# A graph network's second layer: counts as stationary operand, stored counts staged, six gathered tiles in every pair

## The chip, the cores and the metric

One core of one Trainium2 chip. The metric is the device time of one execution in microseconds (us), the median of the runs shown. Engines by the names of the profile: PE is TensorE (matmuls), PEld its weight loads, DVE VectorE, ACT ScalarE, POOL GpSimd (here it issues the gathers), SP the engine that issues the other transfers.

## The reference, cut to what matters

12500 nodes with 32 features, 200000 edges sorted by destination `dst`. Both layers normalise the node features, clip at zero, send something along the edges, and add it up at the destinations. The second layer is the plain one:

```python
h = jnp.maximum(_layernorm(x, axis=-1), 0.0)
neigh = jax.ops.segment_sum(h[src], dst, num_segments=12500)
x = x + (1.0 + eps) * h + neigh
```

The first layer (a small network per edge, and products of its weights with the source's features) comes before it and takes most of the time.

## The kernel before

**Tiles.** Nodes lie as 128 partitions x 98 slots (node = partition x 98 + slot). Edges are cut into tiles of 128, 16 tiles make a pair, and there are 98 pairs. `h` is kept as three bf16 parts that add up to the float32 value: `h_split`, 128 x 98 x 96, and also as `table_2` in DRAM.

**Two ways to sum.** In the second layer an even pair *gathers* its first 6 tiles and an odd pair its first 7 (`GATHERS`): POOL fetches the 128 source rows of a tile by one indirect transfer (L569), DVE makes a one-hot matrix of the destinations within a window of 128 nodes (`one_hot`, L1498), and PE multiplies the two (`window_sums`, L832). The other 10 or 9 tiles are *counted*, without any gather. Their edges are sorted, so each tile has at most 12 destinations (`SPAN`). For a tile, DVE makes two one-hot matrices (`keyed`): `is_part` (128 edges x 128 partitions, L1514) and `is_key` (128 edges x 99 slots x 12 destinations, 1188 columns, L1516). PE multiplies them in three matmuls of 396 columns (L1022), which gives, for every partition, slot and destination, how many edges of the tile go that way. ACT copies these counts from PSUM to SBUF as bf16 (`counts_out`, L775). When all tiles of a pair are there, PE adds up `h` times counts over the 98 slots (`counted_sums`, L990): per slot one matmul with the 96 feature columns of `h_split` stationary and the counts of all tiles moving, 12 columns from each of 10 or 9 tiles (120 or 108), read in runs of 12. The result has features on partitions and must be turned: ACT copies it out (`counted_out`, L757), PE transposes it (`turned`, L1002), ACT copies it again (`turned_out`, L764). One matmul with a small one-hot matrix, `place`, then puts the sums into the window (`counted_window`, L1008), and DVE adds both windows to the accumulator (L1530, L1536).

**Stored counts.** Four of a pair's counted tiles (`PRE`, from pair 2 on) are counted already during the first layer (`pre_keyed` L1402 and L1410, `pre_counts` L913), staged by ACT (`staging`, L688) and written to DRAM (`pre_table`). In the second layer SP loads them back (`pre_in`, L472), 1188 KB in one transfer, straight into the tiles' place in `counts`. So an even pair counts 6 tiles in the second layer and an odd one 5 (`ONLINE`); pairs 0 and 1 count all theirs, 10 and 9.

**Order.** Each engine runs its own list in order and waits on semaphores. During pair i, PE goes tile by tile: three count matmuls for pair i, then a fifth (or a fourth) of the 98 sums for pair i-1, whose counts are complete; near the end the gathered window of pair i and the counted window of pair i-2. `counts` has two buffers, for even and odd pairs; counts leave PSUM through two sets of three banks; the keys have four buffers, and DVE is two tiles ahead. The sums have one PSUM tile, which ACT empties before the next pair's sums. POOL gathers pair after pair, two buffers. SP loads the list of sources for the next gather, then the stored counts of the pair, behind a wait for the sums that last used that buffer. The loop runs over two pairs at a time, from pair 4 on.

Of the kernel before, what the change touches and what calls it, by code (L numbers as in the profile page):

```python
# [29 lines left out]
I32 = mybir.dt.int32  # L30
BF16 = mybir.dt.bfloat16
# [4 lines left out]
P = 128  # L36
# [37 lines left out]
FEW, GATHERED = 6, 7  # L74
CTILES = 2 * TILES - FEW
# [5 lines left out]
FIRST_PRE = 2  # L81
SPOTS = (2, 2, 2, 2, 2, 2)
# [3 lines left out]
GATHERS = (FEW, GATHERED)  # L86
SKIP = [n - FEW for n in GATHERS]
ONLINE = [CTILES - PRE - n for n in SKIP]
WHOLE = [CTILES - n for n in SKIP]
PEELED = 4  # L90
# [6 lines left out]
def online_tiles(i, u):  # L97
    return range(SKIP[u] if isinstance(i, int) and i < FIRST_PRE else SKIP[u] + PRE, CTILES)


def online_before(i, half, u):
    if isinstance(i, int) and i < FIRST_PRE:
        return WHOLE[0] * u
    return sum(ONLINE) * half + (sum(WHOLE) - sum(ONLINE) + ONLINE[0] * u)


def windows_at(i, u):
    return len(online_tiles(i, u)) - 3


def keys_at(u, k):
    return (2 * u + k) % KEYED


def bank_at(i, u, k):
    return (k - 1 if u and k > windows_at(i, u) else k) % 2


def piece(i, u, k):
    steps = len(online_tiles(i, u)) - 1  # L120
    return range(SLOTS * (k - 1) // steps, SLOTS * k // steps)


def build(nc, x, src, src_gathered, dst_gathered, src_counted, dst_counted, dst_groups, dst_tiles, edge_t, sh, w1, b1, w2, b2, si0, si1, eps, out):
# [6 lines left out]
    with ctx:  # L131
# [6 lines left out]
        def sem(name):  # L138
# [6 lines left out]
        space_nodes = sb("space_nodes", [P, 2 * SLOTS * D])  # L145
        space_edges = sb("space_edges", [P, max(CTILES * COUNTED // 2, 5120)])
        h_nm = by_node(space_nodes[:, 0:SLOTS * D])
        scratch = by_node(space_nodes[:, SLOTS * D:])
        counts = [space[:, 0:CTILES * COUNTED // 2].bitcast(BF16)
                  .rearrange("p (t s n) -> p t s n", t=CTILES, n=SPAN)  # L150
# [5 lines left out]
                  .rearrange("p (t n) -> p t n", t=PRE) for u in range(2)]  # L156
# [40 lines left out]
        dst_i = sb("dst_i", [P, GROUPS * TILES], I32)  # L197
        neg_loc = sb("neg_loc", [P, GROUPS * TILES])
# [6 lines left out]
        iota_part = sb("iota_part", [P, P], F16)  # L205
        iota_key = sb("iota_key", [P, COUNTED], F16)
# [6 lines left out]
        def in_keys(*shape):  # L213
# [7 lines left out]
        counted_t = [sb(f"counted_t{u}", [SPLIT, SPREAD]) for u in range(2)]  # L221
# [22 lines left out]
        onehot_2 = [oh[:, :, :].rearrange("p t n -> p (t n)")[:, 0:n * WIN // 2].bitcast(BF16)  # L244
                    .rearrange("p (t n) -> p t n", n=WIN) for oh, n in zip(onehot, GATHERS)]
# [18 lines left out]
                      onehot[0][:, :, :].rearrange("p t n -> p (t n)")[:, FEW * WIN // 2:TILES * WIN]  # L264
# [24 lines left out]
        counted_ps = last_bank[0:SPLIT, 0:SPREAD]  # L289
        turned_ps = win_bank[0:SPREAD, 2 * WIN:2 * WIN + SPLIT]  # L290
# [60 lines left out]
        s_pre_in = [sem(f"s_pre_in{u}") for u in range(2)]  # L351
# [25 lines left out]
        s_counted_t = sem("s_counted_t")  # L377
        s_turned = sem("s_turned")
# [9 lines left out]
        def _(sp):  # L388
# [46 lines left out]
            def pre_out(i, u):  # L435

                sp.wait_ge(s_pre_staged, ROUNDS * (i - FIRST_PRE + 1))
                sp.dma_start(pre_table[i, :, :], staged[u][:, :, :].rearrange("p t n -> p (t n)"))\
                  .then_inc(s_pre_out, 16)
# [18 lines left out]
            sp.dma_start(dst_i[:, 0:PAIRS * GATHERED], dst_gathered).then_inc(s_gathered_in, 16)  # L458
# [5 lines left out]
            def idx_in(i, u, gathers):  # L464

                sp.wait_ge(s_z[1][u], 16 * GATHERS[u] * gathers)
# [1213 lines left out]
```

## Time and profile before

| | |
|---|---|
| three runs | 3003.83, 3004.86, 3006.68 us; median 3004.86 |
| profiled execution | 3007.67 us, of which its span 3005.9 |
| PE busy | 2471.8 us, 82% |
| PEld busy | 1875.5 us, 62% |
| DVE busy | 2573.1 us, 86% |
| ACT busy | 2421.0 us, 81% |
| POOL busy | 2225.5 us, 74% |
| mean granted TensorE clock | 0.976 of 2.4 GHz |

The page cuts the span into 40 slices of 75 us and gives each engine's busy share in tenths:

```profile
PE   5677777777777777777777778775899999999998
DVE  8999999999999999999999999998666666666665
```

The rows are to be read from left to right: the first 28 or so slices are the first layer, where DVE is busy nine tenths and more; then come the second normalisation and the second layer, in which PE is busy nine tenths and more. Shares over the whole span mix the two. A busy PE is not a PE at its peak, as matmuls are pipelined and their ends are modelled; the distance from one start to the next says what one costs. On DVE and ACT, too, an instruction starts somewhat before the one in front has ended, so steps are shorter than durations.

### The profile page before, as it was taken

What the parts mean: (1) busy time and instruction counts of PE and PEld (TensorE: products, weight loads), DVE (VectorE), ACT (ScalarE), POOL (GpSimd) and SP (SyncE); (2) the same over time, 40 slices, a digit from 0 to 9 for tenths busy, and PEclk for the clock granted to TensorE, in tenths of its full rate; (3) what the DMA queues carried; (4) which work ended last, traced back from release to release, by engine and by line L of the source; (5) the groups of instructions that cost most, each with busy time, mean ns of one, the idle gap of its engine ahead of it and who ended that gap; (6) DMA issues with size and microseconds to landing.
All of it is one profiled execution on the core that took longest, in us unless ns stands there. A gap on an engine that the chain in (4) does not pass through costs nothing.

```text
span 3005.9 us, 81606 instructions
## 1 busy us (share of the span) xinstructions
PE 2471.8 (82%) x21481; PEld 1875.5 (62%) x21482; DVE 2573.1 (86%) x4953; ACT 2421.0 (81%) x5689; POOL 2225.5 (74%) x2250
## 2 busy tenths in 40 slices
PE   5677777777777777777777778775899999999998
PEld 4455555555555555555555555554688888888887
DVE  8999999999999999999999999998666666666665
ACT  6788888888888888888888888885777777777774
POOL 6677777777777777777777777775777777777774
PEclk9999999999999999999999999997999999999998
DMA  3222222322222222222223322222344444444443
GB/s 111 57 92 79 90 92 75 94 89 78 91 92 78 92 83 85 92 80 90 92 76 92 93 75 92 79 90 96 109 156 164 149 165 152 161 157 156 164 149 111
DMA packets 201193, 316.78 MB, mean 105 GB/s; under 512 B 113167, under 2 KB 174560, under 8 KB 176352
## 3 DMA queue, kind: packets, MB, share of 16 engines
q1 hardware_dynamic: 130722, 274.88, 25.8%
q0 software_dynamic: 70432, 41.42, 7.6%
q8 instruction: 19, 0.31, 0.0%
q14 instruction: 20, 0.16, 0.0%
HBM read 193.69 MB, written 122.41 MB: 105 GB/s over the span
## 4 chain that ended last, share of the span: by engine, by line
PE 46%; POOL 15%; issue 15%; DVE 11%; DMA 6%; ACT 5%; DVEq 2%; SPq 0%; ACTq 0%; POOLq 0%
PE last_bank L990 16%; POOL z_split L519 14%; PE banks L927 12%; PE banks L1022 10%; DMA z_split<-table,idx 4%; DVE space_edges L1308 4%; ACT space_keys L676 4%; PE banks L901 3%; DVE space_edges L1301 2%; DMA idx<-in_src 2%; DVE h_split L1410 1%; PE banks L913 1%; PE win_bank L832 1%; PE win_bank L1008 1%; PE last_bank L913 1%
## 5 line engine op out<-in xcount | busy, mean ns | idle before, releaser
L519 POOL DMA_INDIRECT z_split<-table,idx x1564 | 1522.6, 974 | 520.5 <-issue 473.1
L927 PE MATMUL banks<-w_sb,space_edges 128*128 128x256 f32 x3136 | 787.3, 396 | 297.7 <-DVE space_edges L1308 294.8
L927 PEld LDWEIGHTS banks<-w_sb,space_edges 128*128 128x128 f32 x3136 | 595.7, 196 | 456.1 <-ACT space_edges L652 184.6
L569 POOL DMA_INDIRECT z_split<-table,idx x637 | 663.6, 1042 | 198.5 <-issue 182.8
L832 PE MATMUL win_bank<-onehot,space_keys 128*32 128x128 f32 x3128 | 377.8, 274 | 154.0 <-DVE space_keys L1340 153.8
L661 ACT ACTIVATE space_edges<-neg_iota,neg_loc 128x128 f32<-128x128 f32 x1564 | 476.4, 394 | 0.2 <-DVE fallback_rows L1199 0.2
L832 PEld LDWEIGHTS win_bank<-onehot,space_keys 128*32 128x32 f32 x3128 | 325.6, 110 | 230.8 <-DVE acc_sb L1258 224.1
L688 ACT ACTIVATE space_nodes<-banks 128x396 bf16<-128x396 f32 x576 | 284.7, 494 | 208.2 <-PE banks L913 200.2
L1319 DVE TENSOR_REDUCE space_keys<-space_edges 128x256 f32<-128x2048 f32 x196 | 444.8, 2269 | 0.0
L775 ACT ACTIVATE space_edges<-banks 128x1188 bf16<-128x1188 f32 x298 | 334.7, 1161 | 98.1 <-PE banks L1022 98.1
L1301 DVE TENSOR_TENSOR space_edges<-banks,space_keys 128x768 f32<-128x768 f32 x391 | 371.2, 949 | 42.9 <-ACT space_keys L676 41.2
L676 ACT ACTIVATE space_keys<-z_split,sh 128x24 f32<-128x24 f32 x1564 | 341.6, 304 | 75.4 <-DMA z_split<-table,idx 74.6
L1022 PE MATMUL banks<-space_keys,is_part 128*128 128x396 bf16 x1641 | 353.2, 333 | 34.0 <-DVE space_keys L1516 18.0
L775 ACT ACTIVATE space_nodes<-banks 128x1188 bf16<-128x1188 f32 x249 | 283.4, 1159 | 112.0 <-PE banks L1022 111.1
L1514 DVE TENSOR_SCALAR is_part<-iota_part,src_part 128x128 bf16<-128x128 f16 x549 | 151.7, 276 | 256.7 <-PE banks L1022 249.4
L1516 DVE TENSOR_SCALAR space_keys<-iota_key,key 128x1188 bf16<-128x1188 f16 x549 | 310.9, 566 | 0.0
L990 PEld LDWEIGHTS last_bank<-space_edges,h_split 128*96 128x96 bf16 x4802 | 282.2, 121 | 23.7 <-issue 0.2
L990 PE MATMUL last_bank<-space_edges,h_split 128*96 128x120 bf16 x4802 | 286.7, 214 | 0.0
L688 ACT ACTIVATE space_nodes<-last_bank 128x396 bf16<-128x396 f32 x576 | 284.6, 494 | 0.0
L990 PEld LDWEIGHTS last_bank<-space_nodes,h_split 128*96 128x96 bf16 x4802 | 265.5, 121 | 29.2 <-ACT space_nodes L775 0.6
L652 ACT ACTIVATE space_edges<-banks,b_sb 64x512 f32<-64x512 f32 x392 | 265.5, 677 | 5.9 <-PE banks L901 0.9
L990 PE MATMUL last_bank<-space_nodes,h_split 128*96 128x108 bf16 x4802 | 268.7, 209 | 0.7 <-ACT counted_t L757 0.4
(143 smaller groups left out, 3192.1 us busy)
## 6 DMA issues: line engine op xcount, KB each, us to landing
pre_table<-space_nodes SPq DMA_DIRECT2D x96, 1188.0 KB, 4.5
space_edges<-pre_table SPq DMA_DIRECT2D x48, 1188.0 KB
space_nodes<-pre_table SPq DMA_DIRECT2D x48, 1188.0 KB
z_split<-table,idx POOLq DMA_INDIRECT x2201
space_keys<-in_edge_t SPq DMA_DIRECT2D x196, 128.0 KB
idx<-in_src SPq DMA_DIRECT2D x196, 4.0 KB
sh<-in_sh SPq DMA_DIRECT2D x196, 16.0 KB
table<-h_split SPq DMA_DIRECT2D x5, 384.0 KB, 2.3
```

The lines of the kernel that those rows point to most:

```text
L519: pool.indirect_dma_start(out=z[j][:, t, :], out_offset=None, in_=table_dram, in_offset=bass.IndirectOffsetOnAxis(ap=idx[j][:, t:t + 1], a ...
L569: pool.indirect_dma_start(out=z_split[u][:, t, :], out_offset=None, in_=table_2, in_offset=bass.IndirectOffsetOnAxis(ap=idx[u][:, t:t + 1] ...
L661: act.activation(distance[:, t, :], neg_iota[:, :], ACT.Abs, scale=-1.0, bias=neg_loc[:, bass.ds(g * TILES + t, 1)]).then_inc(s_distance, 1)
L676: act.activation(z_v[:, t // 4, :, t % 4, :], z[j][:, t, 0:3 * MUL].rearrange("p (m i) -> p m i", m=3), ACT.Copy, scale=sh_sb[j][:, t, 0:1 ...
L688: act.activation(staged[u][:, t, b * BANK_KEYS:(b + 1) * BANK_KEYS], pre_ps[(ROUNDS * u + r) % 2], ACT.Copy).then_inc(s_pre_staged, 1)
L775: act.activation(counts[u][:, t, :, :].rearrange("p (b s) n -> p b (s n)", b=3), counts_ps[bank_at(i, u, k)][:, :, 0:BANK_KEYS], ACT.Copy) ...
L832: mm = pe.matmul(win_ps[rows_of[k], :], rows[:, t, :], onehot[:, t, :], start=(t == 0), stop=(t == tiles - 1))
L927: mm = pe.matmul(w_ps[q][:, t, :], hid[q][:, t * P:(t + 1) * P], w2_sb[:, :], start=True, stop=True)
L990: mm = pe.matmul(counted_ps[:, skip * SPAN:].rearrange("d (t n) -> d t n", n=SPAN), h_split[:, s, :], counts[1 - u][:, skip:, s, :], start ...
L1022: mm = pe.matmul(counts_ps[bank_at(i, u, k)][:, b, 0:BANK_KEYS], is_part[b4][:, :], is_key[b4][:, b * BANK_KEYS:(b + 1) * BANK_KEYS], star ...
L1301: dve.tensor_tensor(prod_bc[q][:, :, 0:3, :, :].rearrange("p t m o i -> p m t (o i)"), w[:, :, 192:256].unsqueeze(1).broadcast_to([P, 3, 4 ...
L1319: dve.tensor_reduce(sm[:, :, :, :].rearrange("p t c o -> p (t c o)"), products_bc[:, 0:1024 * halves].rearrange("p (n i) -> p n i", i=MUL) ...
```

## The change

All pairs are alike: 6 gathered tiles and 10 counted ones, of which 4 stored and 6 counted in the second layer (pairs 0 and 1 count ten).

`counts` is laid out by slot: for each of 99 slots 128 adjoining bf16 columns, 12 for each of the ten tiles and 8 that are zero. In `counted_sums` the counts of a slot are the stationary operand, 128 columns, and the 96 feature columns of `h_split` move. The result has destinations on partitions, so the turn and its two ACT copies go; one copy brings it to `counted_sb`.

ACT writes the counts of a tile, in both layers, in runs of 12. SP loads the stored counts in three transfers of 396 KB into a buffer of their own, `pre_sb`, and DVE copies each third to its place in `counts` (`pre_copy`). DVE fills the eight zero columns of both buffers once.

The one-hot matrices of the gathered tiles are made tile by tile, by the form of instruction that `is_part` has, from an f16 list of numbers `neg_iota_16`, where they were made three or four tiles at a time from float32.

The diff, cut:

```diff
-FEW, GATHERED = 6, 7
-CTILES = 2 * TILES - FEW
+COUNTED_SLOTS = 3 * SLOTS_BANK
+GATHERED = 6
+CTILES = 2 * TILES - GATHERED
...
-        counts = [space[:, 0:CTILES * COUNTED // 2].bitcast(BF16)
-                  .rearrange("p (t s n) -> p t s n", t=CTILES, n=SPAN)
+        counts = [space[:, 0:COUNTED_SLOTS * P // 2].bitcast(BF16)
+                  .rearrange("p (s c) -> p s c", c=P)
                   for space in (space_edges, space_nodes)]
...
+        pre_sb = places[:, 2 * PAIRS * GATHERED:2 * PAIRS * GATHERED + PRE * COUNTED // 2].bitcast(BF16)\
+            .rearrange("p (s c) -> p s c", c=PRE * SPAN)
...
-        counted_ps = last_bank[0:SPLIT, 0:SPREAD]
-        turned_ps = win_bank[0:SPREAD, 2 * WIN:2 * WIN + SPLIT]
+        counted_ps = last_bank[:, 0:SPLIT]
...
-            def pre_in(i, u):
-
-                sp.wait_ge(s_counted, i - 1)
-                sp.dma_start(counts[u][:, SKIP[u]:SKIP[u] + PRE, :, :].rearrange("p t s n -> p (t s n)"),
-                             pre_table[i, :, :]).then_inc(s_pre_in[u], 16)
+            def pre_in(i):
+
+                for q in range(3):
+                    if not isinstance(i, int) or i > FIRST_PRE:
+                        sp.wait_ge(s_pre_copied, 3 * (i - FIRST_PRE - 1) + q + 1)
+                    rows = slice(SLOTS_BANK * q, SLOTS_BANK * (q + 1))
+                    sp.dma_start(pre_sb[:, rows, :],
+                                 pre_table[i, :, BANK_KEYS * PRE * q:BANK_KEYS * PRE * (q + 1)])\
+                      .then_inc(s_pre_in[q], 16)
...
-                    act.activation(staged[u][:, t, b * BANK_KEYS:(b + 1) * BANK_KEYS],
-                                   pre_ps[(ROUNDS * u + r) % 2], ACT.Copy).then_inc(s_pre_staged, 1)
+                    act.activation(staged[u][:, b * SLOTS_BANK:(b + 1) * SLOTS_BANK, t, :],
+                                   pre_ps[(ROUNDS * u + r) % 2].rearrange("p (s n) -> p s n", n=SPAN),
+                                   ACT.Copy).then_inc(s_pre_staged, 1)
...
-                used = slice(SKIP[u] * SPAN, SPREAD)
-                act.activation(counted_t[u][:, used], counted_ps[:, used], ACT.Copy).then_inc(s_counted_t, 1)
-
-            def turned_out(i, u):
-
-                act.wait_ge(s_turned, i - 1)
                 if not isinstance(i, int) or i >= 4:
                     act.wait_ge(s_counted_win, i - 3)
-                act.activation(counted_sb[u][:, :], turned_ps, ACT.Copy).then_inc(s_counted_sb, 1)
+                act.activation(counted_sb[u][:, :], counted_ps[0:SPREAD, :], ACT.Copy).then_inc(s_counted_sb, 1)
...
                     act.activation(
-                        counts[u][:, t, :, :].rearrange("p (b s) n -> p b (s n)", b=3),
-                        counts_ps[bank_at(i, u, k)][:, :, 0:BANK_KEYS],
+                        counts[u][:, :, t * SPAN:(t + 1) * SPAN].rearrange("p (b s) n -> p b s n", b=3),
+                        counts_ps[(online_before(i if isinstance(i, int) else FIRST_PRE + u) + k) % 2][:, :, 0:BANK_KEYS]
+                        .rearrange("p b (s n) -> p b s n", n=SPAN),
                         ACT.Copy).then_inc(s_counts_out, 1)
...
-                        pe.wait_ge(s_counted_t, i - 1)
-                skip = SKIP[1 - u]
-                for s in piece(i, u, k):
-                    mm = pe.matmul(counted_ps[:, skip * SPAN:].rearrange("d (t n) -> d t n", n=SPAN),
-                                   h_split[:, s, :], counts[1 - u][:, skip:, s, :],
+                        pe.wait_ge(s_counted_sb, i - 1)
+                for s in piece(i, k):
+                    mm = pe.matmul(counted_ps, counts[1 - u][:, s, :], h_split[:, s, :],
                                    start=(s == 0), stop=(s == SLOTS - 1))
...
-                pe.transpose(turned_ps, counted_t[u][:, :], identity[0:SPLIT, 0:SPLIT]).then_inc(s_turned, 1)
...
-                dve.tensor_tensor(
-                    onehot_2[u][:, a:b, :],
-                    neg_iota[:, :].unsqueeze(1).broadcast_to([P, b - a, WIN]),
-                    neg_loc[:, bass.ds(i * GATHERED + a, b - a)].unsqueeze(2).broadcast_to([P, b - a, WIN]),
-                    ALU.is_equal).then_inc(s_onehot[1], 1)
+                for t in range(a, b):
+                    same = dve.tensor_scalar(onehot_2[u][:, t, :], neg_iota_16[:, :],
+                                             neg_loc[:, bass.ds(i * GATHERED + t, 1)], None, ALU.is_equal)
+                same.then_inc(s_onehot[1], 1)
...
+            def pre_copy(i, u, q):
+
+                if q == 0:
+                    dve.wait_ge(s_counted, i - 1)
+                dve.wait_ge(s_pre_in[q], 16 * (i - FIRST_PRE + 1))
+                rows = slice(SLOTS_BANK * q, SLOTS_BANK * (q + 1))
+                dve.tensor_copy(counts[u][:, rows, 0:PRE * SPAN], pre_sb[:, rows, :]).then_inc(s_pre_copied, 1)
...
-                    if t < 2:
+                    if t < len(HALVES):
                         one_hot(i, u, t)
                     if t == 0 and old:
                         place_counted(i, u)
+                    if 1 <= t < 4 and old:
+                        pre_copy(i, u, t - 1)
...
+            dve.memset(counts[0][:, :, SPREAD:P], 0.0).then_inc(s_pads, 1)
             for t in range(AHEAD):
-                keyed(0, 0, 0, t)
...
+            dve.memset(counts[1][:, :, SPREAD:P], 0.0).then_inc(s_pads, 1)
```

## Rows read from the trace of the kernel before

**Rows 1.** Stretch, its us, busy us of PE, PEld, DVE, ACT, POOL; clock, DMA, GB/s.

```profile
60.00:2120.00 2060.00, 1578.47 (x9036) 1107.00 (x9037) 1965.83 (x3294) 1740.48 (x4859) 1525.49 (x1565) 0.97 0.28 85
...
2500.00:2600.00 100.00, 98.29 (x1410) 84.24 (x1408) 64.58 (x185) 75.54 (x88) 77.44 (x75) 1.00 0.49 159
```

**Rows 2.** Timeline, 2500 to 2520 us, TensorE: start us, us, engine, line.

```profile
2500.41 1.18 PE L1022 MATMUL banks<-space_keys,is_part 128*128 128x396 bf16 x6 [0.28 <-issue]
...
2501.43 1.07 PE L990 MATMUL last_bank<-space_nodes,h_split 128*96 128x108 bf16 x19
...
2502.43 0.67 PE L1022 MATMUL banks<-space_keys,is_part 128*128 128x396 bf16 x3
...
2502.93 1.12 PE L990 MATMUL last_bank<-space_nodes,h_split 128*96 128x108 bf16 x20
...
2503.89 0.25 PE L1002 MATMUL win_bank<-identity,counted_t 96*120 96x96 f32 x1
...
2503.98 0.67 PE L1022 MATMUL banks<-space_keys,is_part 128*128 128x396 bf16 x3
...
2510.05 1.43 PE L990 MATMUL last_bank<-space_edges,h_split 128*96 128x120 bf16 x24
...
2511.33 0.25 PE L1002 MATMUL win_bank<-identity,counted_t 96*120 96x96 f32 x1
...
2516.16 1.49 PE L990 MATMUL last_bank<-space_edges,h_split 128*96 128x120 bf16 x25
...
2517.95 1.18 PE L1022 MATMUL banks<-space_keys,is_part 128*128 128x396 bf16 x6 [0.30 <-issue]
```

**Rows 3.** Groups of instructions by line and shape, 2200 to 2950 us.

```profile
L569 POOL DMA_INDIRECT z_split<-table,idx x557 | 581.7, 1044 | 169.7 <-issue 161.2 <-DMA idx<-in_src_gathered 8.5
...
L775 ACT ACTIVATE space_edges<-banks 128x1188 bf16<-128x1188 f32 x258 | 290.0, 1161 | 81.7 <-PE banks L1022 81.7
...
L990 PEld LDWEIGHTS last_bank<-space_edges,h_split 128*96 128x96 bf16 x4167 | 244.3, 121 | 20.0
...
L1022 PEld LDWEIGHTS banks<-space_keys,is_part 128*128 128x128 bf16 x1416 | 123.9, 97 | 70.3 <-ACT space_nodes L775 17.8
...
L832 PE MATMUL win_bank<-onehot,z_split 128*96 128x128 bf16 x552 | 44.5, 218 | 0.0
```

**Rows 4.** Timeline, 2500 to 2520 us, VectorE.

```profile
2501.83 0.52 DVE L1516 TENSOR_SCALAR space_keys<-iota_key,key 128x1188 bf16<-128x1188 f16 x1
2502.27 0.31 DVE L1514 TENSOR_SCALAR is_part<-iota_part,src_part 128x128 bf16<-128x128 f16 x1
...
2506.33 0.28 DVE L1530 TENSOR_TENSOR acc_sb<-acc_sb,win_bank 96x128 f32 x1 [0.84 <-PE win_bank L1008]
...
2506.76 0.28 DVE L1536 TENSOR_TENSOR acc_sb<-acc_sb,win_bank 96x128 f32 x1
2506.99 0.25 DVE L1514 TENSOR_SCALAR is_part<-iota_part,src_part 128x128 bf16<-128x128 f16 x1
2507.16 0.69 DVE L1516 TENSOR_SCALAR space_keys<-iota_key,key 128x1188 bf16<-128x1188 f16 x1
...
2507.77 0.54 DVE L1498 TENSOR_TENSOR onehot<-neg_iota,neg_loc 128x384 bf16<-128x384 f32 x1
```

**Rows 5.** Groups by line and shape, 2200 to 2950 us, VectorE.

```profile
L1516 DVE TENSOR_SCALAR space_keys<-iota_key,key 128x1188 bf16<-128x1188 f16 x471 | 267.9, 569 | 0.0
...
L1498 DVE TENSOR_TENSOR onehot<-neg_iota,neg_loc 128x384 bf16<-128x384 f32 x129 | 69.6, 539 | 0.0
...
L1498 DVE TENSOR_TENSOR onehot<-neg_iota,neg_loc 128x512 bf16<-128x512 f32 x43 | 29.2, 678 | 0.0
```

**Rows 6.** Timeline, 30 to 75 us, VectorE.

```profile
31.68 0.76 DVE L1174 CAST iota_key<-h_split 128x1188 f16<-128x1188 int32 x1
```

**Rows 7.** Groups by line and shape, 2040 to 2170 us, ScalarE.

```profile
L607 ACT ACTIVATE space_nodes<-space_nodes 128x512 f32<-128x512 f32 x5 | 3.1, 630 | 10.3 <-DVE space_nodes L1075 10.3
L733 ACT ACTIVATE h_split<-space_nodes 128x512 bf16<-128x512 f32 x5 | 3.1, 630 | 0.0
```

More of the change, by code:

```diff
@@ L81 @@
 FIRST_PRE = 2
+ONLINE = CTILES - PRE
 SPOTS = (2, 2, 2, 2, 2, 2)
@@ L85, with online_tiles, online_before, windows_at @@
 AHEAD = 2
[L86 to L90, printed above, removed]
+HALVES = [(0, GATHERED // 2), (GATHERED // 2, GATHERED)]
 def message_tiles(g):
     return LAST_TILES if isinstance(g, int) and g == LAST else TILES
-def online_tiles(i, u):
-    return range(SKIP[u] if isinstance(i, int) and i < FIRST_PRE else SKIP[u] + PRE, CTILES)
-def online_before(i, half, u):
+def online_tiles(i):
+    return range(CTILES) if isinstance(i, int) and i < FIRST_PRE else range(PRE, CTILES)
+def online_before(i):
     if isinstance(i, int) and i < FIRST_PRE:
[L103 to L120, printed above, removed]
+        return CTILES * i
+    return ONLINE * i + FIRST_PRE * PRE
+def windows_at(i):
+    return len(online_tiles(i)) - 3
+def piece(i, k):
+    steps = len(online_tiles(i)) - 1
     return range(SLOTS * (k - 1) // steps, SLOTS * k // steps)
@@ L350, in build @@
         s_pre_out = sem("s_pre_out")
-        s_pre_in = [sem(f"s_pre_in{u}") for u in range(2)]
+        s_pre_in = [sem(f"s_pre_in{q}") for q in range(3)]
+        s_pre_copied = sem("s_pre_copied")
+        s_pads = sem("s_pads")
         s_gathered_in = sem("s_gathered_in")
@@ L567, in gather_pair @@
                 pool.sem_inc(s_started, 1)
-                for t in range(GATHERS[u]):
+                for t in range(GATHERED):
                     pool.indirect_dma_start(
@@ L805, in far_flag, with far_sums @@
                                      min_val=0, max_val=1)
-            def far_sums(k, i, j, rows, group, flag, gathered_tiles=0):
+            def far_sums(k, i, j, rows, group, flag):
                 with pe.If(flag):
@@ L1009, in counted_window, with second_layer @@
                   .then_inc(s_counted_win, 1)
-            def second_layer(i, half, u):
-                before, windows = online_before(i, half, u), windows_at(i, u)
-                for k in range(len(online_tiles(i, u))):
-                    tile, b4 = before + k, keys_at(u, k)
+            def second_layer(i, n, u):
+                phase = online_before(i if isinstance(i, int) else FIRST_PRE + u)
+                for k in range(len(online_tiles(i))):
+                    tile, b4 = online_before(i) + k, (phase + k) % KEYED
                     if k == 0:
@@ L1630, in by_tile, with counted @@
         return a[place].reshape((GROUPS, P, TILES) + a.shape[1:])
[L1632 to L1637 removed]
+    def counted(a):
+        return a.reshape(PAIRS, 2 * TILES, P)[:, GATHERED:].transpose(2, 0, 1).reshape(P, PAIRS * CTILES)
     def gathered(a):
[L1641 to L1644 removed]
+        return a.reshape(PAIRS, 2 * GROUP)[:, 0:GATHERED * P].reshape(PAIRS, P, GATHERED)
     arrays = {
```

184 lines of the change are left out of this document (82 added, 102 removed).

## The prediction

> **What bounds the kernel now.** I read the busy table by stretch first [rows 1]. Up to 2120 us the first layer runs with VectorE busy 1966 of 2060 us; in the second layer TensorE is busy 98.3 of 100 us at a granted clock of 1.00 (2.4 GHz), VectorE 64.6, ScalarE 75.5, GpSimd 77.4. Nearly all of the diff lies in the second layer, so its steady period is what counts. The reader should find there that TensorE stands still almost nowhere.
>
> The timeline of TensorE gives the period [rows 2]: from the six count matmuls at 2500.41 to the next six at 2517.95 are 17.54 us for two pairs. Stepping from start to start, one group of three count matmuls takes 0.50 (2502.43 to 2502.93), a counted sum with 108 moving columns 0.96/20 = 0.048, one with 120 columns 1.28/24 = 0.0533, the turn 0.09. The rest is standing: 19 sums that should take 0.91 take 1.00 at 2501.43, since the next counts wait for a PSUM bank to be copied out, and 25 sums that should take 1.33 take 1.79 at 2516.16 (start of the next trip).
>
> GpSimd is just as full, which its 77% hides [rows 3]: a gather takes 1.044 and 169.7/557 = 0.305 passes before each, 13 x 1.349 = 17.5 us of the 17.54. A change that only shortened TensorE would win nothing.
>
> VectorE's work per two pairs, by start-to-start steps [rows 4, 5]: a key pair is 0.17 (2506.99 to 2507.16) and then 0.44 (2501.83 to 2502.27) or, when GpSimd is in the way, 0.61 (2507.16 to 2507.77); the mean duration of 0.569 less the overlap of 0.08 with the next instruction makes 0.49. 11 x 0.66 = 7.3; four one-hots, 0.54 (three) and 0.68 long less 0.08, 2.0; two places of 128 columns, like an is_part, 0.2 each; two pairs of additions 0.43 + 0.23 = 0.66 each, 1.3. Sum 11.0, and 64.6% of 17.54 is 11.3: the list is complete but for 0.3, and some 6 us are free.
>
> **The change part by part, per two pairs.**
>
> *TensorE.* 98 sums per pair keep their number, but the counts become stationary (128 columns) and 96 feature columns move. The step from 108 to 120 columns costs 0.0053, 0.00044 per column, so 96 columns cost 0.0425 if the load stays hidden. Before: 98 x (0.048 + 0.0533) = 9.93; after: 196 x 0.0425 = 8.33; -1.60. Is the load hidden? The load of 96 columns in these sums is 121 ns long, and the load of 128 adjoining bf16 columns of the count matmuls only 97 [rows 3]: the wider load is the shorter one, and today's longer one hides already. I take it as hidden; the other end is a load that goes by columns, in the rivals. Two turns go: -0.17. The odd pairs get a sixth counted tile: +0.50. One gathered tile less: -0.08 at most [rows 3]. Sum 17.54 - 1.60 - 0.17 + 0.50 - 0.06 = 16.2. What is late next is the bank: ScalarE begins each pair with the last tile of the pair before and the copy of the sums, then copies tile 0, and the third counts wait for that. Today 19 sums cover it but for 0.09, and in the odd pairs 24 sums cover it wholly. With 19 sums of 0.0425 = 0.81 in both, 0.19 is open each time: +0.3. TensorE alone: 16.5.
>
> *GpSimd.* 12 gathers x 1.349 = 16.2 at most: no longer in the way.
>
> *ScalarE.* Twelve count copies at 1.16 less 0.08 overlap, and two short copies of the sums instead of four: 13.0 and a little. The copies now write runs of 12 elements 256 B apart. Runs of 32 elements at a stride cost what a contiguous 512 costs, 630 against 630 ns [rows 7], so I take no extra. About a quarter of a us more per copy would still hide ((16.5 - 13.4)/12, with 0.4 for the short ones). The same holds for the 1152 staging copies of the first layer; at 10% of 0.49 each they would be 58 us of ScalarE work beside a busy VectorE. The bounds are 0 and 58; I take 0.
>
> *VectorE* is where the change pays. One more key pair: 12 x 0.66 = 7.9. Four TENSOR_TENSOR one-hots become twelve TENSOR_SCALARs of 128 columns, of the form of the is_part instruction: 12 x 0.17 = 2.0, nothing won or lost. Places 0.4 and additions 1.3 stay. New are six copies of 33 x 48 = 1584 bf16 elements; no row shows such a copy. One end: the rate of the key instruction, whose 1188 columns step 0.44 where the 128 of an is_part step 0.17, so 0.27/1060 = 0.255 ns per element: a step of 0.17 + 1456 x 0.255 = 0.54. Other end: the rate of the old one-hot, (678 - 539)/128 = 1.09 ns per element [rows 5]: 0.17 + 1456 x 1.09 = 1.76. In between lies the one wide tensor_copy of the trace, CAST of 1188 elements in 0.76 us [rows 6], half the key instruction's rate; 1584 elements at that rate are 0.76 + 396 x 0.52 = 0.97, a step of 0.89. I take that: same operation, one SBUF source, and the copy's destination is broken into 33 rows where the key instruction's is one run. 6 x 0.89 = 5.3. VectorE: 7.9 + 2.0 + 0.4 + 1.3 + 5.3 = 16.9, and with the 0.3 that today's list leaves open some 17.1. That is above TensorE's 16.5, so VectorE becomes the bound.
>
> The key instruction shows that 16-bit data in one run goes at about four elements per cycle [rows 4, 5]; by that alone the copies would cost 3.2 and TensorE would stay the bound at 16.5. The Trainium skill speaks against it (Vector Engine (DVE) Microarchitecture Reference, section 5.1, Performance modes): both read ports serve one source only if the outermost counts of source and destination are both even or equal. Here one run of 1584 is written to 33 rows, so two per cycle would remain, which gives the sum above; no row here shows such a shape.
>
> *Waits.* The first copy of a pair waits for the sums of two pairs back and for its load. Behind it on VectorE stand the keys of tile 4 on, the second one-hots and the additions; TensorE has four key buffers filled then, and wants tile 4 some 5 us later. The copies are wanted a pair later. The stored counts now come as three loads through one buffer on SP, each behind the copy of the pair before; from that copy to the next want are some 8 us for 396 KB, where today 1188 KB land unnoticed between the start of a pair and that of the next. Nothing is waited for there.
>
> *Once.* Pair 1 has ten tiles for nine: +1.2 of ScalarE [rows 3]. Two fillings of the pad, 792 elements at 1.09 ns [rows 5]: +0.9 each. Together +3.
>
> **Sum.** Pairs 2 to 97 are 48 periods: 48 x (17.54 - 17.1) = 21. 21 - 3 = 18. The profiled execution took 3007.67 (span 3005.9 and 1.8 around it): 2989.7. It lies 2.8 above the median of 3004.86: **2987 us**.
>
> **Rivals.**
> - *Full-rate copies.* They go like the key instruction. VectorE 15.1, TensorE 16.5 ends last: 48 x 1.04 = 50, less 3: 2958. For it: all operands are 16-bit. Against: the broken destination.
> - *VectorE over today's period (slower).* Same copies, but each of the now 24 small and 12 wide key-like instructions meets GpSimd. At 0.58 instead of 0.49 behind each key, 12 x 0.09 = 1.1 more: 18.2, 48 x 0.66 = +32, with the 3: 3037. It turns slower from 17.5 on. For it: the 0.61 step; against: the mean of today already holds such meetings.
> - *The load shows (slower).* 128 columns at 0.00044 + 0.002 make 0.058 per sum, 196 x 0.0155 = +3.0 on 16.2: 19.2, 48 x 1.7 = +80: 3085. Against it the 97 ns.
> - *One element per cycle in the copies.* 6 x 1.76 = 10.6: VectorE 22.4, 48 x 4.9 = +234: 3239.
> - *The change doesn't do what it says*: the turn is gone but ScalarE's broken writes cost it the same; then ScalarE at 17.5 (each of the twelve a third longer) gives no change, 3005.
>
> **How the numbers follow.** Half-rate copies with VectorE as bound 0.47 (own range 2960 to 3008: 0.44 behind each key brings it to TensorE's 16.5, and the upper end is today's period); full rate 0.24; VectorE over today's period 0.15; load shows 0.06; one per cycle 0.04; no change 0.04. What this kernel's measurement can tell from no change is about 0.2%, 6 us. Faster: 0.37 of the first, all of the second: 0.61. Same: 0.09 of the first, 0.04 of the third, 0.03 of the last: 0.16. Slower: 0.23. The range of 8 in 10 takes in full-rate copies below and most of the slow rival above: 2950 to 3035.
>
> **What would show it.** In the profile after: the copy's mean duration (0.97 right, about 0.6 or 1.8 wrong), VectorE near fully busy in the second layer and TensorE waiting for keys; sums at steps near 0.043 with a load under 121 ns; GpSimd with gaps beyond 0.3; a period near 17.1. Wrong would be a period under 16.7 with TensorE full, or staging copies over 0.5 us and a longer first layer.

## The result, and the profile after

| | before | after |
|---|---|---|
| median | 3004.08 us (20 runs, 3000.62 to 3009.11) | 2999.78 us (20 runs, 2997.78 to 3004.59) |
| profiled execution, its span | 3007.67, 3005.9 us | 3000.46, 2998.7 us |

The ratio after to before is 0.9985, with a 95% interval of 0.9978 to 0.9992. The kernel became faster by some 4 us where 18 were forecast, and the gain did not come from where the forecast put it.

The busy table of the kernel after by stretch answers to [rows 1]; the columns are the same (PE, PEld, DVE, ACT, POOL, clock, DMA, GB/s):

```profile
60.00:2120.00 2060.00, 1576.63 (x9043) 1104.83 (x9040) 1966.39 (x3307) 1741.99 (x4859) 1524.50 (x1567) 0.97 0.30 85
2500.00:2600.00 100.00, 95.91 (x1409) 74.11 (x1406) 93.43 (x272) 77.76 (x79) 65.25 (x68) 1.00 0.57 151
```

The first layer is as it was (VectorE 1966 busy us in both, a staging copy of ScalarE 494 or 495 ns in both), so ScalarE's staging in broken runs cost nothing. In the second layer VectorE has gone from 64.6 to 93.4 and GpSimd from 77.4 to 65.3.

The groups of the kernel after by line and shape, 2200 to 2900 us, answer to [rows 3, 5]; the last two columns are busy us with the mean ns of one, and the idle time in front with what ended it:

```profile
L1489 DVE TENSOR_SCALAR space_keys<-iota_key,key 128x1188 bf16<-128x1188 f16 x476 | 254.4, 534 | 0.0
L1487 DVE TENSOR_SCALAR is_part<-iota_part,src_part 128x128 bf16<-128x128 f16 x475 | 125.8, 265 | 37.2 <-PE banks L998 30.7 <-issue 5.2
L1498 DVE COPY space_edges<-places 128x1584 bf16<-128x1584 bf16 x120 | 115.7, 964 | 0.0
...
L568 POOL DMA_INDIRECT z_split<-table,idx x476 | 462.6, 972 | 237.5 <-issue 121.0 <-PE win_bank L822 116.5
...
L974 PEld LDWEIGHTS last_bank<-h_split,space_nodes 128*128 128x128 bf16 x3881 | 186.4, 98 | 28.3
...
L765 ACT ACTIVATE space_edges<-banks 128x1188 bf16<-128x1188 f32 x238 | 267.9, 1161 | 91.8 <-PE banks L998 91.8
```

The copy takes 964 ns for the 970 forecast, the load of 128 columns 98 ns for 97, ScalarE's copy the same 1161 ns. GpSimd, which before waited for nothing but its own issue and the lists of sources, now waits 116.5 of 700 us for the windows. All these steps held. Yet the period (the time of two pairs, which is one trip of the loop), read from one counted window to the one two pairs on, is **17.67 us** for 17.53 before: not 0.44 shorter, as forecast, but 0.14 longer.

Two stretches of VectorE's timeline after (2500 to 2520 us) show what the sum had left out (start us, duration, instruction):

```profile
2507.26 0.57 DVE L1473 TENSOR_SCALAR onehot<-neg_iota,places 128x128 bf16<-128x128 f16 x3
2507.74 0.46 DVE L1504 TENSOR_SCALAR place<-iota_part,column 120x128 f32<-120x128 f16 x1
2508.27 0.26 DVE L1487 TENSOR_SCALAR is_part<-iota_part,src_part 128x128 bf16<-128x128 f16 x1
...
2514.88 0.28 DVE L1517 TENSOR_TENSOR acc_sb<-acc_sb,win_bank 96x128 f32 x1
2515.54 0.26 DVE L1487 TENSOR_SCALAR is_part<-iota_part,src_part 128x128 bf16<-128x128 f16 x1 [0.38 <-PE banks L998]
```

From `place` to the next instruction it is 0.53 (0.69 in 39 of 79 pairs; mean 0.61) where the short instruction needs 0.2. What stands between them is the `value_load` of a flag (L1555), which says whether a pair has edges outside its windows. It reads one number into a register, and the busy times do not count it (engine, operation, duration in ns, first and last start):

```profile
L1555 DVEq TENSOR_LOAD <-table x2: 301/308/314, 2507.4 to 2516.5; - x2
```

And at the trip's end the step behind the last addition is 0.66 for the usual 0.23: the jump back to the loop's head. The bracket names the count matmuls as the releaser, but the step is 0.66 in every trip.

**Where the 4 us came from.** The two profiled executions are 7.2 us apart, the medians 4.3. In the profiled ones the last 98 sums start at 2973.95 us before and at 2973.99 after, so all work up to there nets to nothing. In the first four periods of the second layer after gains 5.2 us (67.66 for 72.91): before lost 2.7 in the first one alone, most of it in one wait for a gather, while TensorE after, which found its keys ready, needed 16.80, 16.87, 16.91 and 17.08. The wait, from the timeline of before:

```profile
2145.24 0.59 PE L832 MATMUL win_bank<-onehot,z_split 128*96 128x128 bf16 x7 [2.46 <-DMA z_split<-table,idx]
```

The 44 periods that follow, at 17.67, give 4.7 back. What is left lies in the tail, the work behind the loop. Its TensorE rows, first of before, then of after:

```profile
2973.95 4.85 PE L990 MATMUL last_bank<-space_nodes,h_split 128*96 128x108 bf16 x98 [0.45 <-ACT counted_t L757]
...
2981.77 15.70 PE L854 MATMUL banks<-identity,acc_sb 96*128 96x96 f32 x98 [0.47 <-DVE acc_sb L1536]
```

```profile
2973.99 4.33 PE L974 MATMUL last_bank<-h_split,space_nodes 128*128 128x96 bf16 x98 [0.63 <-ACT counted_sb L756]
...
2980.11 12.75 PE L844 MATMUL banks<-identity,acc_sb 96*128 96x96 f32 x98 [0.60 <-DVE acc_sb L1517]
```

From the sums to the closing transposes 7.82 became 6.12 (shorter sums, no turns and no two copies between). The transposes themselves are the same work in both kernels and fell from 15.70 to 12.75. The windows show at what clock; before and after, 2985 to 2990 us, it is the first column behind the five engines:

```profile
2985.00:2990.00 5.00, 5.00 (x33) 4.87 (x32) 4.29 (x7) 1.14 (x2) 3.51 (x7) 0.50 0.16 63
```

```profile
2985.00:2990.00 5.00, 4.98 (x42) 4.82 (x41) 4.25 (x9) 1.28 (x3) 4.57 (x8) 1.00 0.32 125
```

Before, TensorE had stood four times just ahead, between turns and windows (0.39, 0.48, 0.34 and 0.47 us), and the granted clock was 0.50 (1.2 GHz) here; after, it had stood twice (0.47 and 0.60), and the clock was 1.00 (2.4 GHz). The pauses alone do not settle the clock: e10 below has the same tail with the same two (0.47 and 0.59), yet it ran part of its transposes at 0.50 and needed 14.59 us for them. One of its windows:

```profile
2945.00:2950.00 5.00, 5.00 (x33) 4.84 (x31) 4.27 (x7) 1.14 (x2) 3.50 (x7) 0.54 0.26 98
```

The rest of the tail's gain is at the very end, where SP waits for TensorE's own sequencer, 4.3 us before and 1.6 after (engine and line, what is waited for, us, times, longest):

```profile
SPq L131 <- PEq L131: 4.3, 1, 4.3
```

```profile
SPq L121 <- PEq L121: 1.6, 1, 1.6
```

Together the tail is 31.95 us before and 24.7 after. Another execution of the old tail (e8 below) took 31.0. The new tail took 25.2 in e1, e2, e5 to e7 and e9, 26.3 in e10 and 27.4 in e3, where the clock fell as well. That is a gain of 4 to 7 us, 6 to 7 in most. Two parts of it are in every execution: the 1.7 us from the sums to the transposes, and some 3 in SP's wait (1.3 to 1.6 for 4.3). The transposes vary from 12.75 to 15.83 us, in part with the clock. The tail covers what the medians won, and the forecast had none of it.

### The profile page after: what moved, and what is told of

The parts are those of the page before. It is cut to its first block, busy times and chain, and to the rows that moved or that the text cites. A ratio compares the mean times of both kernels' runs of the same rounds, so it can differ in the third digit from the quotient of the medians.

```text
span 2998.7 us, 83630 instructions
## 1 busy us (share of the span) xinstructions
PE 2448.5 (82%) x21481; PEld 1786.9 (60%) x21482; DVE 2822.2 (94%) x5734; ACT 2453.5 (82%) x5640; POOL 2136.2 (71%) x2200
## 4 chain that ended last, share of the span: by engine, by line
PE 40%; issue 17%; POOL 14%; DVE 13%; DMA 6%; ACT 6%; DVEq 2%; SPq 1%; ACTq 0%; POOLq 0%
POOL z_split L518 14%; PE banks L917 12%; PE banks L998 11%; PE last_bank L974 9%; DMA z_split<-table,idx 4%; DVE space_edges L1282 4%; ACT space_keys L675 3%; PE banks L891 3%; DVE space_keys L1489 2%; ACT space_nodes L765 2%; DMA idx<-in_src 2%; DVE h_split L1384 2%; DVE space_edges L1275 1%; PE banks L903 1%; DVE space_edges L1498 1%
## 5 line engine op out<-in xcount | busy, mean ns | idle before, releaser
L518 POOL DMA_INDIRECT z_split<-table,idx x1564 | 1521.5, 973 | 521.4 <-issue 478.7
L568 POOL DMA_INDIRECT z_split<-table,idx x588 | 575.0, 978 | 284.7 <-issue 151.7
L660 ACT ACTIVATE space_edges<-neg_iota,places 128x128 f32<-128x128 f32 x1564 | 476.5, 395 | 0.0
L998 PE MATMUL banks<-space_keys,is_part 128*128 128x396 bf16 x1788 | 390.5, 335 | 55.9 <-DVE space_keys L1489 24.9
L765 ACT ACTIVATE space_nodes<-banks 128x1188 bf16<-128x1188 f32 x298 | 334.7, 1162 | 74.9 <-PE banks L998 70.0
L1489 DVE TENSOR_SCALAR space_keys<-iota_key,key 128x1188 bf16<-128x1188 f16 x598 | 320.7, 536 | 0.0
L1282 DVE TENSOR_TENSOR space_edges<-banks,space_keys 128x512 f32<-128x512 f32 x391 | 265.5, 679 | 0.0
L974 PEld LDWEIGHTS last_bank<-h_split,space_edges 128*128 128x128 bf16 x4802 | 231.2, 98 | 35.8 <-issue 0.4
L974 PEld LDWEIGHTS last_bank<-h_split,space_nodes 128*128 128x128 bf16 x4802 | 230.1, 98 | 35.3 <-ACT space_nodes L765 0.8
L974 PE MATMUL last_bank<-h_split,space_edges 128*128 128x96 bf16 x4802 | 244.3, 206 | 0.0
L974 PE MATMUL last_bank<-h_split,space_nodes 128*128 128x96 bf16 x4802 | 243.2, 206 | 0.8 <-ACT counted_sb L756 0.6
```

The costliest lines, as they stand in the source:

```text
L518: pool.indirect_dma_start(out=z[j][:, t, :], out_offset=None, in_=table_dram, in_offset=bass.IndirectOffsetOnAxis(ap=idx[j][:, t:t + 1], a ...
L568: pool.indirect_dma_start(out=z_split[u][:, t, :], out_offset=None, in_=table_2, in_offset=bass.IndirectOffsetOnAxis(ap=idx[u][:, t:t + 1] ...
L660: act.activation(distance[:, t, :], neg_iota[:, :], ACT.Abs, scale=-1.0, bias=neg_loc[:, bass.ds(g * TILES + t, 1)]).then_inc(s_distance, 1)
L765: act.activation(counts[u][:, :, t * SPAN:(t + 1) * SPAN].rearrange("p (b s) n -> p b s n", b=3), counts_ps[(online_before(i if isinstance ...
L974: mm = pe.matmul(counted_ps, counts[1 - u][:, s, :], h_split[:, s, :], start=(s == 0), stop=(s == SLOTS - 1))
L998: mm = pe.matmul(counts_ps[(phase + k) % 2][:, b, 0:BANK_KEYS], is_part[b4][:, :], is_key[b4][:, b * BANK_KEYS:(b + 1) * BANK_KEYS], start ...
```

## The experiments

The theory (A): VectorE is the bound, as forecast, but its list has control instructions that cost time of their own, and they were missing from the sum. The rival (B): something else holds the period, such as TensorE, ScalarE's bank or the trip's end, and VectorE's fullness is only apparent. "Before" stood at 3003.12 to 3004.61 us in the three sets of runs below; each ratio is to the kernel before, and gains in us are against the 2999.78 of the kernel after.

**e1, three even pieces.** The stored counts loaded and copied in pieces of 34, 32 and 32 slots in place of 33 each.

```
+THIRDS = [(0, 34), (34, 66), (66, 98)]
...
-                rows = slice(SLOTS_BANK * q, SLOTS_BANK * (q + 1))
+                rows = slice(*THIRDS[q])
```

> The changed kernel with its stored counts copied in pieces of 34, 32 and 32 slots in place of 33, 33 and 33. Theory A (VectorE is full: the period of 17.67 us is the sum of its own steps, and an odd number of destination rows against one source run halves the copies' rate): a copy takes about 0.6 us in place of 0.96, VectorE needs some 15.6 us a period, TensorE ends last at 16.5, the kernel takes about 2950. Theory B (TensorE, ScalarE and the loop's end hold the period, VectorE only fills the time): the copies get shorter, the period stays near 17.6 and the kernel near 3000. If the row count is not what sets the rate, the copies stay at 0.96 and nothing moves.

Measured: 2990.22 us, ratio 0.9951 [0.9934, 0.9968]. Groups of e1, 2200 to 2900 us:

```profile
L1499 DVE COPY space_edges<-places 128x1536 bf16<-128x1536 bf16 x81 | 44.3, 547 | 0.0
...
L569 POOL DMA_INDIRECT z_split<-table,idx x484 | 553.8, 1144 | 147.6 <-issue 132.3 <-PE win_bank L823 8.9 <-DMA idx<-in_src_gathered 6.4
```

The copy of 1536 elements takes 547 ns where that of 1584 took 964: an even or an odd count of rows decides between some 0.25 and 0.5 ns an element (1632 elements in 34 rows take 573 ns here; in e7 below 31 rows of 1488 take 916, 33 rows of 1584 take 966). The Trainium skill's rule that the forecast leaned on (Vector Engine (DVE) Microarchitecture Reference, section 5.1, Performance modes) is borne out at both its ends. But the kernel won 10 us, not 40: the periods alternate between 16.95 and 17.85. VectorE is down to 82.1 of 100 us, and the gathers have grown from 972 to 1144 ns. With the 0.305 us before each [rows 3], 12 x (1.144 + 0.305) = 17.4 is the mean period: GpSimd holds it. How a gather grows is seen in the timelines of e1, GpSimd and then VectorE:

```profile
2500.59 1.16 POOL L569 DMA_INDIRECT z_split<-table,idx  x1 [0.30 <-issue]
2502.05 1.84 POOL L569 DMA_INDIRECT z_split<-table,idx  x1 [0.30 <-issue]
...
2508.15 0.95 POOL L569 DMA_INDIRECT z_split<-table,idx  x1 [0.30 <-issue]
```

```profile
2501.06 0.57 DVE L1499 COPY space_nodes<-places 128x1632 bf16<-128x1632 bf16 x1
...
2502.15 0.55 DVE L1499 COPY space_nodes<-places 128x1536 bf16<-128x1536 bf16 x1
...
2503.22 0.55 DVE L1499 COPY space_nodes<-places 128x1536 bf16<-128x1536 bf16 x1
```

The gather that meets two copies takes 1.84, one that meets none 0.95. Over 2300 to 2800 us of e1 the gathers beside a fast copy (34 or 32 rows) average 1.48 us (117 of them), those beside no copy and no addition 0.96 (152); beside the slow copies of the kernel after it is 0.98. The Trainium skill has the reason ready (SBUF — State Buffer, section SBUF: two separate sides): VectorE's two-port modes take the port pair that GpSimd uses, as a lock for the whole instruction, and GpSimd's transfers are held up meanwhile. The fast copies agree. The key instructions, as fast per element [rows 4, 5], do not: the gathers that meet no copy and no addition average 0.95 in the kernel after and 0.97 in e1. Nor is this the whole: in e9 below such gathers average 1.10, and in e7 those beside slow copies alone 1.10. What lengthens these is open.

**e2, no flag on VectorE.** Left out are the load of the flag and the branch that it guards, on VectorE alone.

```
-                    if t == 0:
-                        flag = dve.value_load(table[0:1, i, ANY_COL:ANY_COL + 1], min_val=0, max_val=1)
...
-                    if t == windows_at(i) + 1:
-                        with dve.If(flag):
...
```

> The changed kernel without VectorE's load of the flag in the second layer and without the branch on it (the treatment of edges outside the windows, which this data never needs). Theory A: the step behind a place falls from 0.53 and 0.69 to 0.2, the period from 17.67 to about 16.85, the kernel to about 2965. Theory B: period near 17.6, kernel near 3000.

Measured: 2963.61 us, ratio 0.9859 [0.9843, 0.9875]; period 16.81, and the step behind `place` 0.20. Two instructions that the profile does not count as busy were worth 36 us, twice the forecast gain of the whole change. (e5 wins as much by moving the load alone.)

**e3, VectorE's loop over four pairs.** To halve the price of the jump back.

```
-            for i in range(1, 4):
+            for i in range(1, 6):
                 second_layer(i, i % 2)
-            with dve.Fori(2, PAIRS // 2) as n:
-                for u in range(2):
-                    second_layer(2 * n + u, u)
+            with dve.Fori(1, (PAIRS - 2) // 4) as n:
+                for m in range(4):
+                    second_layer(4 * n + 2 + m, m % 2)
```

> The changed kernel with VectorE's loop of the second layer running over four pairs a trip in place of two (six pairs ahead of it in place of four); the other engines' loops as they are. Theory A: the 0.43 us at the end of VectorE's trip is paid every second period only, 23 times 0.43 less, about 10 us: 2990. Theory B, in which it is TensorE's own loop end that counts: 3000.

Measured: 3051.94 us, ratio 1.0152 [1.0135, 1.017]: a clear miss for both theories. Inside a trip the period is 16.81, but at the trip's end VectorE stands (timeline of e3, then its DMA queues between 2200 and 2900 us: packets, MB, share of 16 engines):

```profile
2534.79 0.28 DVE L1517 TENSOR_TENSOR acc_sb<-acc_sb,win_bank 96x128 f32 x1
2538.47 0.25 DVE L1487 TENSOR_SCALAR is_part<-iota_part,src_part 128x128 bf16<-128x128 f16 x1 [3.39 <-issue]
```

```profile
q14 instruction: 110, 0.90, 0.3%
```

In before, after and e5 that stretch has no transfer of instructions at all; in e3 there are 110, six for each of the 18.6 trips. The step over the jump to the head of the longer body is 3.68 (mean 3.75) for the 0.66 of the shorter one. The Trainium skill (Runtime: NRT & Kernel Launch, section Instruction fetch mechanics) says that a taken branch to a place outside the instructions at hand must first fetch them; the transfers agree.

**e4, the old tail without pauses.** The kernel before with twelve idle matmuls, three in each gap between the last sums and the closing transposes.

```
+            def filler(n):
+                for _ in range(n):
+                    pe.matmul(counts_ps[1][:, 0, 0:384], is_part[0][:, :], is_key[0][:, 0:384], start=True, stop=True)
...
+            filler(3)
```

> The kernel before with twelve extra matmuls of 384 columns into an unused bank, three in each of the four gaps of TensorE between the last counted sums and the closing transposes. If the tail's gain of the changed kernel is the granted clock (1.00 in its closing transposes, 0.50 in the kernel before): the clock stays at 1.00, the 98 transposes take about 12.7 us in place of 15.7, and the kernel ends some 2 to 3 us earlier, about 3001. If the gain is only the missing turn: the clock makes no difference, the fillers add up to 2 us, 3004 to 3006.

Measured: 3003.42 us, ratio 0.9997 [0.9988, 1.0006]. In its profile the clock stays at 1.00 from 2980 to 2995 us, and the transposes take 13.5 us for 15.7 before and 14.6 in e8. That agrees with the pauses as the cause of the lower clock, but it is one execution, e10 speaks against the pauses alone, and 2 us are below what the times can tell; the wait for TensorE's sequencer stays at 4.3. What makes that wait shorter in the kernel after is open.

**e5, the flag loaded behind a copy.** Nothing is left out; the load moves from t = 0, behind `place`, to t = 2, behind the second copy.

```
-                    if t == 0:
+                    if t == 2:
                         flag = dve.value_load(table[0:1, i, ANY_COL:ANY_COL + 1], min_val=0, max_val=1)
```

> The changed kernel with one line moved: VectorE loads the flag of a pair behind the second copy of stored counts (t = 2) instead of behind the short place instruction (t = 0). Nothing is left out. In the changed kernel the load behind the place costs 0.33 to 0.49 us, while the two loads of window bases that stand behind the 0.52 us key instructions cost nothing (the next instruction starts 0.43 later as everywhere). Theory A (the load is work of VectorE's sequencer, exposed only where the instruction before it is short): behind a copy of 0.96 us it is hidden, the place step falls to 0.20, the period from 17.67 to 16.8 to 16.9 us, the kernel to 2965 (2961 to 2970), as in the run without the flag. Rival: the load waits for the engine to run empty wherever it stands; then the copy at t = 2 is followed by a step of 1.2 to 1.4 for 0.89, the period stays at 17.6 and the kernel at 3000 (2996 to 3004).

Measured: 2961.91 us, ratio 0.9863 [0.9846, 0.9879]; period 16.81. VectorE's timeline in e5:

```profile
2506.05 0.28 DVE L1504 TENSOR_SCALAR place<-iota_part,column 120x128 f32<-120x128 f16 x1
2506.24 0.24 DVE L1487 TENSOR_SCALAR is_part<-iota_part,src_part 128x128 bf16<-128x128 f16 x1
...
2508.82 0.96 DVE L1498 COPY space_nodes<-places 128x1584 bf16<-128x1584 bf16 x1
2509.71 0.24 DVE L1487 TENSOR_SCALAR is_part<-iota_part,src_part 128x128 bf16<-128x128 f16 x1
```

The step behind `place` is 0.19, and behind the copy, where the load now stands, the same 0.89 as behind the copies without one. The same load costs 0.33 or 0.49 behind a short instruction and nothing behind a long one.

**e6, even pieces and no flag.** e1 and e2 together; the flag's branch on VectorE is left out.

```
+THIRDS = [(0, 34), (34, 66), (66, 98)]
-                    if t == 0:
-                        flag = dve.value_load(table[0:1, i, ANY_COL:ANY_COL + 1], min_val=0, max_val=1)
...
-                        with dve.If(flag):
...
```

> Even rows (34, 32 and 32 slots) and no flag on VectorE together; left out is the branch that the flag guards on VectorE. Each alone took 10 and 36 us. Theory A (with even rows GpSimd is what holds the period, since its gathers are longer beside the copies): VectorE's 0.86 us a period win nothing more, the period stays near 17.4, gathers near 1.15, the kernel 2990 (2983 to 2993), which is slower than without the flag alone. Rival (the even rows leave VectorE or the order of its waits as the bound): the gains add, the period falls to 16.5, TensorE is full, the kernel 2950 (2945 to 2956).

Measured: 2995.98 us, ratio 0.9975 [0.9965, 0.9985]; period 17.55, gathers 1158 ns. What was worth 36 us in e2 wins nothing on top of e1; it is 6 us slower, though the two intervals touch. GpSimd is the bound, 12 x (1.158 + 0.305) = 17.56.

**e7, one even piece.** The kernel after with pieces of 34, 33 and 31 slots; nothing is left out.

```
+THIRDS = [(0, 34), (34, 67), (67, 98)]
```

> The changed kernel with pieces of 34, 33 and 31 slots: one copy of three has an even count of rows, nothing is left out. Theory A (an even copy saves VectorE 0.42 us and lengthens gathers in proportion to the time of such copies): VectorE's period 17.67 - 2 x 0.42 = 16.83, gathers near 0.972 + 0.174/3 = 1.03, GpSimd 12 x 1.335 = 16.0, so VectorE still holds it: 2965 (2960 to 2972), better than all three even. Rival (any such copy hinders GpSimd as three do): gathers at 1.15, period 17.4, 2990 (2985 to 2996).

Measured: 2960.73 us, ratio 0.9862 [0.9846, 0.9879]; period 16.81, gathers 1044 ns. The piece of 31 slots is as slow per element as that of 33, so it is the odd count and not the size that decides. One fast copy of three gives four times the gain of three (39 us for 10).

**e8, no flag in the kernel before.** The same lines as in e2 are left out.

```
-                    if t == 0:
-                        flag = dve.value_load(table[0:1, i, ANY_COL:ANY_COL + 1], min_val=0, max_val=1)
...
-                        with dve.If(flag):
...
```

> The kernel before without the flag load and its branch on VectorE (the branch is left out). Theory A (in the kernel before VectorE has some 6 us free in each period, so its control instructions cost nothing there): 3004 (3000 to 3008), period 17.55 unchanged. Rival (the flag load stands in a chain that TensorE or the gathers wait for, so its cost is not new with the change): the period falls by up to 0.86, the kernel to 2970 (2963 to 2985).

Measured: 3004.83 us, ratio 1.0003 [0.9994, 1.0013]; period 17.53. In the kernel before the flag was free. The change made it cost 36 us.

**e9, both reliefs.** e5 and e7 together; nothing is left out.

```
+THIRDS = [(0, 34), (34, 67), (67, 98)]
...
-                    if t == 0:
+                    if t == 2:
                         flag = dve.value_load(table[0:1, i, ANY_COL:ANY_COL + 1], min_val=0, max_val=1)
```

> Both reliefs of VectorE together: the flag loaded behind the second copy, and one piece of three even (34, 33 and 31 slots). Nothing is left out. Each alone stood at a period of 16.81 us to within 0.01, though VectorE's sums differ. Theory A (16.81 is TensorE's own period: sums and counts, 0.18 for a bank in each pair, 0.61 at the trip's end): the period stays 16.81, VectorE gets idle time, the kernel stays at 2961 (2957 to 2965). Rival (VectorE still holds the period and the equal 16.81 is chance): 17.67 - 0.86 - 0.84 = 16.0, or GpSimd's 12 x 1.335 = 16.0, the kernel 2925 (2918 to 2935).

Measured: 2961.87 us, ratio 0.9857 [0.984, 0.9873]; period 16.82, VectorE 91.8 of 100 us busy. The waits of TensorE and the gathers of e9, 2200 to 2900 us:

```profile
PE banks L999 <- ACT space_nodes L766: 19.1, 42, 0.5
L569 POOL DMA_INDIRECT z_split<-table,idx x500 | 548.3, 1097 | 152.4 <-issue 152.4
```

TensorE has no wait of weight but that for a bank, once a trip, so what remains is its own period. GpSimd is a rival here, since it is just as full, 12 x (1.097 + 0.305) = 16.82, and waits for nothing. But no matmul waits for a gather, and in e2, e5 and e7, at the same period, GpSimd still waits for the windows (35 to 50 of 700 us). So e2, e5 and e7 were not stopped at 16.81 by VectorE: theory B is right for the relieved kernels, theory A for the kernel as it was changed.

**e10, TensorE's load of the flag moved too.** e9 with that load behind the first counted sums; nothing is left out.

```
-                    if k == 0:
-                        flag = pe.value_load(table[0:1, i, ANY_COL:ANY_COL + 1], min_val=0, max_val=1)
...
                     if k >= 1 and (not isinstance(i, int) or i >= 1):
                         counted_sums(i, u, k)
+                    if k == 1:
+                        flag = pe.value_load(table[0:1, i, ANY_COL:ANY_COL + 1], min_val=0, max_val=1)
```

> The run before this one, with TensorE's load of the same flag moved as well: from ahead of the first counts of a pair to behind the first counted sums (k = 1). Nothing is left out. At the trip's end the next six counts start 1.46 us after the last twenty sums for 0.85 at other places. Theory A (part of these 0.61 us is the flag load, as on VectorE, the rest the loop's end): the period falls by 0.2 to 0.45 to 16.4 to 16.6, the kernel to 2945 (2938 to 2953). Rival (the 0.61 is the loop's end and the wait for the bank; behind the queue of matmuls the load costs nothing at either place): 16.81, 2961 (2957 to 2965).

Measured: 2956.73 us, ratio 0.9839 [0.9822, 0.9855], the lowest median of all runs, 48 us under the kernel before (its interval overlaps with those of e5, e7 and e9). The 5 us over e9 are a third of the 16 expected, for a reason that the periods show: the first four are 16.18, 16.33, 16.25 and 16.25, so TensorE did gain 0.56; then they rise to a mean near 16.75. The timeline of TensorE at a trip's end and the gathers of e10:

```profile
2512.78 1.01 PE L975 MATMUL last_bank<-h_split,space_edges 128*128 128x96 bf16 x20
2513.63 1.25 PE L997 MATMUL banks<-space_keys,is_part 128*128 128x396 bf16 x6
```

```profile
L569 POOL DMA_INDIRECT z_split<-table,idx x503 | 549.0, 1091 | 153.3 <-issue 145.1 <-DMA idx<-in_src_gathered 7.0 <-PE win_bank L823 1.2
```

The counts follow the sums in 0.85 where it was 1.46 at the trip's end and 1.09 between its two pairs; some of that comes back in other steps, and 0.56 is left. So the 0.56 is the price of both loads of a period, one ahead of each pair's counts. But 12 x (1.091 + 0.305) = 16.75, and TensorE now stands ahead of the gathered windows (10.2 of 700 us, none in e9): GpSimd is the bound again. Why the gathers are longer in e9 and e10 than in e7, with the same copies, is open.

## Why the prediction was wrong, step by step

- *The copies.* Right: 964 ns and a step of 0.89, half the fast rate because of 33 rows. e1 shows the other side of the rule.
- *TensorE's sums.* Right: 19 in 0.81 is 0.0426 each, the load of 128 columns hidden at 98 ns. The rival in which the load shows did not come.
- *Staging, ScalarE, GpSimd's twelve gathers.* Right: unchanged, 1161 ns, and off the bound. That GpSimd was as full as TensorE before is in line with e8, where its gathers have no wait of weight but for their own issue. Its gathers even fell from 1044 to 972 ns; the forecast had left this open ("at most").
- *VectorE becomes the bound.* Right, and e2, e5 and e7 show it in three different ways.
- *VectorE's sum.* **Here it failed.** The list had 0.3 left open for all that is no counted instruction, found by comparing 11.0 us of steps with a busy share of 64.6%. But the page does not count register loads and branches as busy, so the share could not contain them, and [rows 4] come from an engine that was idle for 6 us a period, beside which they cost nothing (e8: 0 us). On a full engine they cost 2 x 0.41 for the flags and 0.43 for the jump back, 1.25. The keys came cheaper than forecast, 12 x 0.62 = 7.5 for 7.9. With these, 7.5 + 1.95 + 0.4 + 1.3 + 5.3 + 1.25 = 17.7 for the 17.67 measured. The forecast 17.1 was on the winning side of 17.53, the true sum on the losing one. The slow rival "VectorE over today's period" had the right sign for the steady loop but the wrong cause: key instructions slowed by GpSimd are not what happened (534 ns for 569 before). Its time leaves out the 3 us of the one-off terms that it names: 3040, not 3037.
- *TensorE alone, 16.5.* A little low: 16.81, and e10 puts 0.56 of it on TensorE's own flag loads. The standing of 0.46 at the trip's end [rows 2] had been carried along in the sum, not looked into. The rival with full-rate copies, 2958, rested on it and on a free GpSimd; e1 took 2990, since the faster copies hold the gathers up.
- *The one-off terms.* Missed: the forecast looked at the period and never at what follows the loop. The tail's 4 to 7 us are all that the change won. That the clock stayed up there is seen in the profile of after, though not in those of e3 and e10; what sets it is not shown, and its share is too small to be shown by the times.

The time landed in the range by luck, as two misses offset each other: the forecast had some 21 us of gain too much in the loop and some 7 too little at its end.

## What to carry to other kernels

Before work is moved to an engine with free time, list what stands in its program beyond the counted instructions (register loads, branches, the loop's end), and price it as if it were exposed: an idle engine hides it, a full one does not, and then a load is best placed behind a long instruction. Where three engines lie within 10% of each other, ask of each faster instruction whom it hinders: here three fast copies were worth a quarter of one. And look at the tail by itself, with the granted clock beside it.

## What the runs showed of the hardware that was not expected

- A `value_load` on VectorE costs 0.33 to 0.49 us behind the short `place` (after), and nothing behind a copy of 0.96 us (e5). On TensorE, ahead of a pair's first counts, two of them cost 0.56 a period, and behind a queue of sums nothing (e10).
- The jump back of VectorE's loop costs 0.43 us with a body of two pairs and some 3.5 with one of four, with transfers of instructions to be seen in the queue (e3).
- A copy at some 0.25 ns an element lengthens the gather beside it from 0.96 to 1.48 us on average, one at 0.5 ns to 0.98, and the key instruction, at 0.25 too, hardly at all (e1, after); e7 and e9 have longer gathers beside slow copies and keys, for a reason that is open.
- Before, the 114 of 371 gathers (2300 to 2800 us) that meet a float32 one-hot (TENSOR_TENSOR, L1498) average 1.27 us, the others 0.95. In the kernel after, whose one-hots are made from f16, the mean of all gathers is 972 ns for 1044.
